# Cross-attention scores from one multiplied projection, x loaded behind four weight matrices, its statistics inside the search rounds

## Chip, core and metric

One core of a Trainium2 chip. The time is device microseconds of one execution; a program of one core has no other core to wait for. Engines: PE (TensorE), DVE (VectorE), ACT (ScalarE), POOL (GpSimd), SP (SyncE, which only issues transfers here).

## The reference, cut to what matters

```
def xattn(h, adj_raw, Wq, Wk, gamma_raw):          # h: ctx_512 (4, 512, 128), adj_raw: layernorm(x)
    Q = (h @ Wq.T) in 4 heads of 32;  K = (h @ Wk.T) in 4 heads of 32
    sim = einsum('bhnd,bhmd->bnm', Q, K) / (sqrt(32) * 4)      # summed over heads: h Wq.T Wk h.T
    threshold = 153rd largest of each row of sim
    A = sigmoid(sim) * (sim >= threshold);  A = (A + A.T) / 2
    gamma = sigmoid(gamma_raw)
    return (1 - gamma) * adj_raw + gamma * A
x = x + xattn(ctx_512, layernorm(x), Wq, Wk, gamma_raw)        # x: (4, 512, 512)
x = x + ffn(layernorm(x), router_w, gate_w, up_w, down_w)      # top 2 of 8 experts, ternary weights
```

The feed-forward part takes gate, up and down matrices of 8 experts (24 matrices of 128 x 4096 elements on chip). Each is scaled by the mean of its absolute values, rounded and clipped to -1, 0, 1.

## The kernel before

The 2048 rows are 16 row tiles of 128, four to each of the four batches. Each engine has one program, written out by hand in the order in which it runs; semaphores join them. An engine's program is strictly in order, so a wait at one instruction holds everything behind it.

**Prelude.** SP loads Wq and Wk (transposed on the host), the router, gamma, then the contexts (`load_ctx`, 256 KB each, two buffers) and x (`load_x`, 1 MB for a batch), with the first weight matrices (`load_weights`, 2 MB each, four stage buffers) among them. PE projects a pair of batches to q and k (L539, L540), ACT copies these out of PSUM (L750, L751), PE multiplies q by k to 128 x 512 tiles of scores (L550), ACT scales them into `sim` (L745). DVE takes row statistics with BN_STATS: `sim_stats` of scores (L963) and `x_stats` of x (L969). From the x statistics come the layernorm coefficients a1 and b1 (L912 to L930, L981 to L983), from the score statistics the two ends of the threshold search.

**Rounds.** The search for the 153rd largest value of each score row takes four rounds (`count`, COUNTS = 4). A round opens with small operations on 128 x 16 tiles (L1004 to L1013), then counts for each of the 16 row tiles how many scores lie above the guess (L1018). Beside the counts, DVE does its part of the weights. In a round three matrices are rounded: one by ACT (L738), two by DVE (L945), and three are clipped by DVE (L951). A fixed table says behind which count each step stands:

```
count({0: lambda: (weight_scales(n + 1), rounded(n + 1)),
       5: lambda: (clip(n + 1), clip(n)),
       8: lambda: (weight_scales(n + 2), rounded(n + 2)),
       12: lambda: clip(n + 2),
       TT - 1: lambda: weight_scales(n + 3)})
```

`weight_scales(g)` (L937, L939) waits for PE's sum (L532) of the absolute values that ACT gathers over a matrix (`magnitude`, L731). `rounded` frees a stage buffer, which SP's next `load_weights` waits for. `rounded(n)` writes one of three buffers `w_out`, and so waits until the matrix rounded three earlier has been stored; POOL issues these stores (L484, 1 MB each) behind the clips. ACT runs two magnitudes and then, for each round, one rounding and three magnitudes, all in order.

**Behind the rounds.** The exact thresholds, the sigmoids, x1 = x + attention through PE, its statistics, the router, the remaining roundings, and then a loop over 39 tiles of routed rows with the experts' matrices (L667, L687), rows gathered and results added by POOL's indirect transfers. A round that misses its target for any row is mended by a slow path (`dve.If(any_bad > 0)`, MAX8 and match_replace), not taken in the profiled execution.

Of the kernel before, what the change touches and what calls it, by code (L numbers as in the profile page):

```python
# [19 lines left out]
P = 128  # L20
EPS = 1e-5
# [32 lines left out]
def build(nc, x, ctxT, wqT, wkT, gamma, routerT, gateT, upT, downT, out):  # L54
    B, N, H = x.shape
    D = wqT.shape[0]
    E = routerT.shape[-1]
    I = gateT.shape[-1]
    RT = N // P
# [39 lines left out]
    with ctx:  # L99
# [3 lines left out]
        def sem(name):  # L103
            return ctx.enter_context(nc.semaphore(name))
# [92 lines left out]
        k_sb = [carve(N) for _ in range(2)]  # L197
        sig = carve(RT * N).rearrange("p (t n) -> p t n", t=RT)
        ctx_sb = [carve(N) for _ in range(2)]
# [12 lines left out]
        below = ctx_sb  # L212
        diag = [v.rearrange("p (t n) -> p t n", t=RT) for v in k_sb]
# [40 lines left out]
        s_ctx_in = [sem(f"ctx_in{u}") for u in range(2)]  # L254
# [4 lines left out]
        s_qk = sem("qk_projected")  # L259
        s_qk_copied = sem("qk_copied")  # L260
# [111 lines left out]
        def _(sp):  # L372
            sp.dma_start(wq_sb[:, :], wqT).then_inc(s_const_in, 16)
            sp.dma_start(wk_sb[:, :], wkT).then_inc(s_const_in, 16)
# [15 lines left out]
            def load_ctx(b):  # L390
                if b >= 2:
                    sp.wait_ge(s_qk, b - 1)
                sp.dma_start(ctx_sb[b % 2], ctxT[b]).then_inc(s_ctx_in[b % 2], 16)

            load_ctx(0)
            load_ctx(1)
            load_x(0)
            load_ctx(2)
            load_ctx(3)
            load_x(1)  # L400
            load_x(2)
            load_weights(0)
            load_x(3)
            load_weights(1)
            for n in range(2, NW):
                load_weights(n)

# [109 lines left out]
        def _(pe):  # L517
# [16 lines left out]

            for pair in range(B // 2):
                for u in range(2):
                    q_bank, k_bank = bank[2 * u], bank[2 * u + 1]
                    pe.wait_ge(s_ctx_in[u], 16 * pair + 16)
                    nc.tensor.matmul(q_bank[:, :], wq_sb[:, :], ctx_sb[u], start=True, stop=True)  # L539
                    nc.tensor.matmul(k_bank[:, :], wk_sb[:, :], ctx_sb[u], start=True, stop=True).then_inc(s_qk, 1)  # L540
                for u in range(2):
                    b = 2 * pair + u
                    pe.wait_ge(s_qk_copied, 2 * b + 2)
                    for t in range(RT):
# [5 lines left out]
                        nc.tensor.matmul(bank[4 + t][:, :], q_sb[u][:, t * P:(t + 1) * P], k_sb[u],  # L550
# [167 lines left out]
        def _(act):  # L718
# [27 lines left out]

            for pair in range(B // 2):
                for u in range(2):
                    act.wait_ge(s_qk, 2 * pair + u + 1)
# [644 lines left out]
```

## Time and profile before

| what | us |
|---|---|
| median of 3 runs | 530.86 (526.49 to 532.36) |
| profiled execution, its own time | 524.02 |
| its span | 522.3 |
| PE, DVE, ACT busy | 346.1, 441.4, 355.1 |
| prelude, to the start of the first round | 42.56 |
| four rounds | 42.56 to 132.79 |

The profile is of one execution, and the 1.7 us between span and own time lie outside the recorded instructions. Busy shares are averages over parts with different limits.

### The profile page before, as it was taken

The page shows a single profiled execution, that of the slowest core. Times are in us where ns is not written, and L with a number is a line of the kernel's source. Part 1 is how long each engine was busy: PE and PEld are TensorE (multiplying, and loading weights), DVE is VectorE, ACT ScalarE, POOL GpSimd, SP SyncE. Part 2 cuts the span into 40 slices and gives each one's busy share as a digit, 9 for nine tenths or more (in the row PEclk, how much of TensorE's full clock was granted, in tenths as well). Part 3 has the DMA queues.
Part 4 walks back from the last instruction along what each step waited for, and adds up shares of the span by engine and source line. Part 5 has one row for each costly group of instructions (what it writes and reads, how often), then busy time and mean ns, then how long its engine had stood idle before and what let it go on. Part 6 is the DMA issues. An engine that isn't in the chain of part 4 may idle for free.

```text
span 522.3 us, 7802 instructions
## 1 busy us (share of the span) xinstructions
PE 346.1 (66%) x1940; PEld 193.5 (37%) x1940; DVE 441.4 (85%) x1045; ACT 355.1 (68%) x424; POOL 133.9 (26%) x118
## 2 busy tenths in 40 slices
PE   5920000000288696961358999999999999999970
PEld 2410000000155464751324555444544555555430
DVE  5889997989799999988898888888878888888850
ACT  3689295655785958758646777767767777777740
POOL 6000100000010000000061434445444554554231
PEclk9975555555598888985559999999999999999995
DMA  6999999999949978350419966757765545444323
GB/s 188 379 429 345 380 376 402 408 408 407 398 168 424 418 285 334 105 219 1 164 45 387 337 151 175 163 116 205 212 169 121 85 69 83 70 65 76 44 41 40
DMA packets 24661, 116.10 MB, mean 222 GB/s; under 512 B 2929, under 2 KB 5233, under 8 KB 17713
## 3 DMA queue, kind: packets, MB, share of 16 engines
q1 hardware_dynamic: 12288, 76.74, 38.9%
q0 software_dynamic: 10224, 34.71, 26.9%
q10 hardware_dynamic: 2112, 4.19, 2.2%
q8 instruction: 20, 0.33, 0.3%
q14 instruction: 17, 0.13, 0.1%
HBM read 79.81 MB, written 35.83 MB: 221 GB/s over the span
## 4 chain that ended last, share of the span: by engine, by line
PE 35%; DVE 23%; issue 14%; DMA 13%; ACT 8%; POOL 4%; DVEq 0%; POOLq 0%; SPq 0%; ACTq 0%
PE bank L667 16%; PE bank L687 8%; DMA rounded_weights<-w_out 6%; DVE arena L1018 5%; ACT w_junk L731 3%; DMA arena<-x_in 3%; PE bank L565 3%; DVE w_out L945 3%; POOL arena L493 3%; DVE w_out L951 2%; DMA out<-arena,tile_tokens 2%; PE bank L677 2%; POOL out L501 1%; PE bank L588 1%; PE bank L596 1%
## 5 line engine op out<-in xcount | busy, mean ns | idle before, releaser
L667 PE MATMUL bank<-arena_w,arena 128*128 x624 | 142.9, 383 | 1.5 <-issue 1.3
L501 POOL DMA_INDIRECT out<-arena,tile_tokens x39 | 69.2, 1774 | 119.2 <-DMA out<-arena,tile_tokens 105.9
L731 ACT ACTIVATE w_junk<-arena_w 128x4096 int8<-128x4096 f32 x24 | 86.7, 3612 | 6.5 <-DMA arena_w<-upT_in 5.8
L667 PEld LDWEIGHTS bank<-arena_w,arena 128*128 128x128 bf16 x624 | 60.1, 99 | 68.2 <-issue 5.4
L532 PE MATMUL bank<-abs_part,ones_f 128*128 128x1 f32 (+2 forms) x36 | 9.4, 330 | 102.5 <-DVE wscale L939 58.0
L687 PE MATMUL bank<-arena_w,arena 128*128 x312 | 73.7, 379 | 1.4 <-ACT arena L836 1.3
L826 ACT ACTIVATE arena<-bank 128x512 f32<-128x512 f32 x78 | 46.7, 598 | 39.2 <-PE bank L667 39.2
L1286 DVE TENSOR_TENSOR arena<-bank,arena 128x512 f32<-128x512 f32 x78 | 53.6, 688 | 23.1 <-ACT arena L830 22.9
L493 POOL DMA_INDIRECT arena<-token_rows,tile_tokens x39 | 45.3, 1161 | 83.2 <-DMA token_rows<-arena 63.6
L484 POOL DMA_DIRECT2D rounded_weights<-w_out x18 | 10.3, 576 | 177.6 <-DVE w_out L951 177.4
L1293 DVE TENSOR_REDUCE arena<-arena 128x1 f32<-128x1024 f32 x39 | 47.6, 1220 | 4.0
L830 ACT ACTIVATE arena<-arena 128x512 f32<-128x512 f32 x78 | 49.2, 631 | 2.5
L738 ACT ACTIVATE w_out<-arena_w,wscale 128x4096 int16<-128x4096 f32 x7 | 26.0, 3709 | 34.2 <-DVE wscale L939 34.2
L532 PEld LDWEIGHTS bank<-abs_part,ones_f 128*128 128x128 f32 x36 | 8.2, 284 | 104.8 <-issue 64.9
L1018 DVE TENSOR_SCALAR_CACHE_REDUCE arena<-arena_w,now 128x512 f32<-128x512 f32 x64 | 44.2, 743 | 0.1
L844 ACT ACTIVATE arena<-bank,arena 128x512 f32<-128x512 f32 x39 | 26.8, 687 | 22.7 <-DMA out<-arena,tile_tokens 17.6
L836 ACT COPY arena<-bank 128x1024 bf16<-128x1024 bf16 x39 | 38.8, 995 | 2.1 <-PE bank L677 2.1
L687 PEld LDWEIGHTS bank<-arena_w,arena 128*128 128x128 bf16 x312 | 29.1, 98 | 29.5 <-issue 2.2
L1297 DVE TENSOR_SCALAR arena<-arena 128x1024 f32<-128x1024 f32 x39 | 30.5, 781 | 1.4
L945 DVE TENSOR_SCALAR w_out<-arena_w,wscale 128x4096 int16<-128x4096 f32 x11 | 25.9, 2352 | 5.2 <-DMA rounded_weights<-w_out 4.7
L1300 DVE TENSOR_SCALAR arena<-arena 128x1024 bf16<-128x1024 f32 x39 | 27.1, 696 | 2.2
L565 PE MATMUL bank<-arena 128*128 128x512 f32 x32 | 24.1, 864 | 7.1 <-ACT arena L770 7.1
(218 smaller groups left out, 584.7 us busy)
## 6 DMA issues: line engine op xcount, KB each, us to landing
rounded_weights<-w_out POOLq DMA_DIRECT2D x18, 1024.0 KB, 10.5
arena_w<-gateT_in SPq DMA_DIRECT2D x8, 2048.0 KB, 12.0
arena_w<-upT_in SPq DMA_DIRECT2D x8, 2048.0 KB, 9.9
arena_w<-downT_in SPq DMA_DIRECT2D x8, 2048.0 KB, 12.3
arena_w<-rounded_weights SPq DMA_DIRECT2D x12, 1024.0 KB, 7.5
arena_w<-rounded_weights SPq DMA_DIRECT2D x12, 512.0 KB
arena<-x_in SPq DMA_DIRECT2D x4, 1024.0 KB, 7.4
out<-arena ACTq DMA_DIRECT2D x4, 1024.0 KB, 8.5
```

Of the source, the lines that this page charges most:

```text
L493: pool.indirect_dma_start(xr_f[i % ROWS_AHEAD], None, rows_dram[:, :], bass.IndirectOffsetOnAxis(ap=tile_tokens[:, i:i + 1], axis=0)).then ...
L501: pool.indirect_dma_start(sums[:, :], bass.IndirectOffsetOnAxis(ap=tile_tokens[:, i:i + 1], axis=0), y_sb[i % 2], None, compute_op=ALU.add ...
L565: last = nc.tensor.matmul(bank[2 + t][:, :], diag[b % 2][:, t, :], x_all[:, b * RT + t, :], start=True, stop=False)
L667: last = nc.tensor.matmul(bank[2 * hf + m][:, :], xT[par][:, k, :], slot_w[:, bass.ds(at + (m * WLEN + k * I + hf * 512), 512)], start=(k ...
L687: last = nc.tensor.matmul(bank[6 + par][:, :], aT[par][:, k, :], slot_w[:, bass.ds(at + (2 * WLEN + k * H), H)], start=(k == 0), stop=(k = ...
L731: nc.scalar.activation(w_junk[:, :], stage[stage_of[n]], ACT.Abs, accum_out=abs_part[:, n:n + 1]).then_inc(s_abs, 1)
L826: nc.scalar.activation(relu_sb[hf], bank[2 * hf][:, :], ACT.Relu).then_inc(s_act_order, 1)
L830: nc.scalar.activation(sq_sb[hf], relu_sb[hf], ACT.Square).then_inc(s_sq, 1)
L945: V.tensor_scalar(rounded_int(n), stage[stage_of[n]], wscale[:, n:n + 1], 1.0, ALU.mult, ALU.min).then_inc(s_w8[stage_of[n]], 1)
L1018: chain.note(V.tensor_scalar(junk[i % RT], sim[:, i, :], now[:, 0, i:i + 1], None, ALU.is_gt, ALU.add, accum_out=now[:, 1, i:i + 1]))
L1286: V.tensor_tensor(act_sb[:, hf * 512:(hf + 1) * 512], bank[2 * hf + 1][:, :], sq_sb[hf], ALU.mult).then_inc(s_act, 1)
L1293: chain(V.tensor_reduce(top, act_sb, AX.X, ALU.max, apply_absolute_value=True))
```

## The change

- The host passes Wq and Wk untransposed. PE multiplies them once into a 128 x 128 product (L533 of the changed kernel), ACT copies it over `wq_sb` (L747), and PE waits for that. Each batch then has one projection (q) in place of two; the second operand of the scores is the context itself. The scores are the same expression, multiplied in another order.
- The contexts have four buffers, and all four are loaded one behind the other. They share memory with `below` and `diag`.
- SP issues four weight matrices directly behind the contexts, then x of batches 0 and 1, then matrix 4, x of batch 2, matrix 5, x of batch 3, and the other matrices.
- `x_stats(j)` stands behind the count of tile 10 of round j, the coefficients a1 and b1 behind the count of tile 13 of the last round.

```diff
-            load_ctx(0)
-            load_ctx(1)
+            for b in range(B):
+                load_ctx(b)
+            for n in range(STAGES):
+                load_weights(n)
             load_x(0)
-            load_ctx(2)
-            load_ctx(3)
             load_x(1)
-            load_x(2)
-            load_weights(0)
-            load_x(3)
-            load_weights(1)
-            for n in range(2, NW):
+            for n in range(STAGES, NW):
                 load_weights(n)
+                if n - STAGES + 2 in (2, 3):
+                    load_x(n - STAGES + 2)
...
+            nc.tensor.matmul(bank[3][:, 0:D], wq_sb[:, :], wk_sb[:, :], start=True, stop=True).then_inc(s_product, 1)
+            pe.wait_ge(s_product_copied, 1)
             for pair in range(B // 2):
                 for u in range(2):
-                    q_bank, k_bank = bank[2 * u], bank[2 * u + 1]
-                    pe.wait_ge(s_ctx_in[u], 16 * pair + 16)
-                    nc.tensor.matmul(q_bank[:, :], wq_sb[:, :], ctx_sb[u], start=True, stop=True)
-                    nc.tensor.matmul(k_bank[:, :], wk_sb[:, :], ctx_sb[u], start=True, stop=True).then_inc(s_qk, 1)
+                    b = 2 * pair + u
+                    pe.wait_ge(s_ctx_in[b], 16)
+                    nc.tensor.matmul(bank[b][:, :], wq_sb[:, :], ctx_sb[b], start=True, stop=True).then_inc(s_q, 1)
...
-                        nc.tensor.matmul(bank[4 + t][:, :], q_sb[u][:, t * P:(t + 1) * P], k_sb[u],
+                        nc.tensor.matmul(bank[4 + t][:, :], q_sb[u][:, t * P:(t + 1) * P], ctx_sb[b],
...
+            act.wait_ge(s_product, 1)
+            nc.scalar.copy(wq_sb[:, :], bank[3][:, 0:D]).then_inc(s_product_copied, 1)
...
+                    if b >= 2:
+                        act.wait_ge(s_sim, RT * (b - 1))
+                    nc.scalar.copy(q_sb[u], bank[b][:, :]).then_inc(s_q_copied, 1)
...
-            x_stats(0)
-            sim_stats(0)
-            x_stats(1)
-            sim_stats(1)
-            x_stats(2)
-            sim_stats(2)
-            x_stats(3)
-            chain.settle()
-            mean_var(slice(0, 1))
-            inverse_roots(0, EPS, 3)
... (a1, b1)
-            sim_stats(3)
+            def x_coefficients():
... (the same operations)
+            for b in range(B):
+                sim_stats(b)
             weight_scales(0)
...
+                       10: lambda: x_stats(j),
                        12: lambda: clip(n + 2),
+                       13: x_coefficients if j == COUNTS - 1 else lambda: None,
```

PE in the prelude, from its first matmul to the scores of the last batch. In the row names `arena` holds contexts, q and k. Before:

```order
L523 MATMUL bank<-router_sb,ones_f 128x32
L539 MATMUL bank<-arena,wq_sb 128x512
L540 MATMUL bank<-arena,wk_sb 128x512
L539 MATMUL bank<-arena,wq_sb 128x512
L540 MATMUL bank<-arena,wk_sb 128x512
L550 MATMUL bank<-arena 128x512 x8
```

The same place in the changed kernel:

```order
L521 MATMUL bank<-router_sb,ones_f 128x32
L533 MATMUL bank<-wk_sb,wq_sb 128x128
L539 MATMUL bank<-arena,wq_sb 128x512 x2
L549 MATMUL bank<-arena 128x512 x8
L539 MATMUL bank<-arena,wq_sb 128x512 x2
L549 MATMUL bank<-arena 128x512 x8
```

One 128 x 128 matmul is new, and each pair of batches has two projections of 128 x 512 in place of four.

DVE from its first statistics to the first operations of the score statistics. Here `st<-arena` is BN_STATS of x, `st<-arena_w` that of the scores. Before:

```order
L969 BN_STATS st<-arena 128x6 x4
L963 BN_STATS st<-arena_w 128x6 x4
L969 BN_STATS st<-arena 128x6 x4
L963 BN_STATS st<-arena_w 128x6 x4
L969 BN_STATS st<-arena 128x6 x4
L963 BN_STATS st<-arena_w 128x6 x4
L969 BN_STATS st<-arena 128x6 x4
L912 TENSOR_TENSOR nw<-st 128x16
...
L983 TENSOR_SCALAR b<-nw,g_rest 128x16
L963 BN_STATS st<-arena_w 128x6 x4
L937 TENSOR_SCALAR wmean<-bank 128x1
```

The same place in the changed kernel:

```order
L966 BN_STATS st<-arena_w 128x6 x16
L940 TENSOR_SCALAR wmean<-bank 128x1
L942 RECIPROCAL wscale<-wmean 128x1
L50 ISA
L915 TENSOR_TENSOR nw<-st 128x16
```

Between the score statistics and the first weight scale nothing stands any more; the 16 BN_STATS of x and the 25 small operations are gone from here. They stand in the rounds, of which this is the last, in the changed kernel, from its second rounding on:

```order
L948 TENSOR_SCALAR w_out<-arena_w,wscale 128x4096
L1018 TENSOR_SCALAR arena,now<-arena_w,now 128x512 x2
L972 BN_STATS st<-arena 128x6 x4
L1018 TENSOR_SCALAR arena,now<-arena_w,now 128x512 x2
L954 TENSOR_SCALAR w_out<-w_out 128x4096
L1018 TENSOR_SCALAR arena,now<-arena_w,now 128x512
L915 TENSOR_TENSOR nw<-st 128x16
...
L981 TENSOR_SCALAR b<-nw,g_rest 128x16
L1018 TENSOR_SCALAR arena,now<-arena_w,now 128x512 x2
L940 TENSOR_SCALAR wmean<-bank 128x1
```

Each round holds four BN_STATS of x more than before, the last one the coefficients too.

## Rows read from the trace of the kernel before

**Rows 1.** The page: the span in 40 slices, busy tenths.

```profile
DVE  5889997989799999988898888888878888888850
PEclk9975555555598888985559999999999999999995
DMA  6999999999949978350419966757765545444323
```

**Rows 2.** The chain that ended last, in order of time: start us, us, what.

```profile
11.81 5.75 DMA arena<-x_in
17.57 10.72 DMA arena<-x_in
28.32 2.48 DVE st L969 x4
...
75.38 15.40 DMA rounded_weights<-w_out
...
99.59 14.41 DMA rounded_weights<-w_out
...
134.54 1.35 DVEq L1045
...
145.13 3.58 issue
148.71 3.70 ACT w_junk L731 x2
```

**Rows 3.** Timeline of PE, prelude: start us, us, engine, line, operation.

```profile
5.26 0.64 PE L523 MATMUL bank<-router_sb,ones_f 128*128 128x32 f32 x2 [5.26 <-DMA g_raw<-gamma_in]
6.23 2.08 PE L539 MATMUL bank<-arena,wq_sb 128*128 128x512 f32 x2 [0.34 <-DMA arena<-ctxT_in]
8.10 1.59 PE L540 MATMUL bank<-arena,wk_sb 128*128 128x512 f32 x2
9.53 1.02 PE L539 MATMUL bank<-arena,wq_sb 128*128 128x512 f32 x2
10.39 1.02 PE L540 MATMUL bank<-arena,wk_sb 128*128 128x512 f32 x2
...
21.55 7.03 PE L550 MATMUL bank<-arena 128*128 128x512 f32 x16
```

**Rows 4.** Timeline of ACT, and PE's first weight sum.

```profile
10.21 0.59 ACT L751 COPY arena<-bank 128x512 f32<-128x512 f32 x1
...
29.11 3.61 ACT L731 ACTIVATE w_junk<-arena_w 128x4096 int8<-128x4096 f32 x1
32.86 0.38 PE L532 MATMUL bank<-abs_part,ones_f 128*128 128x1 f32 x2 [4.28 <-ACT w_junk L731]
33.22 3.62 ACT L731 ACTIVATE w_junk<-arena_w 128x4096 int8<-128x4096 f32 x1 [0.41 <-DMA arena_w<-upT_in]
38.33 3.71 ACT L738 ACTIVATE w_out<-arena_w,wscale 128x4096 int16<-128x4096 f32 x1 [1.40 <-DVE wscale L939]
...
235.45 0.31 ACT L812 ACTIVATE w_out<-w_out 128x128 f32<-128x128 f32 x1 [2.87 <-DVE w_out L1159]
```

**Rows 5.** Timeline of DVE, end of the prelude.

```profile
22.34 2.46 DVE L969 BATCH_NORM_STATS2 st<-arena 128x6 f32<-128x512 f32 x4
24.71 2.46 DVE L963 BATCH_NORM_STATS2 st<-arena_w 128x6 f32<-128x512 f32 x4
35.43 0.23 DVE L983 TENSOR_SCALAR b<-nw,g_rest 128x16 f32<-128x16 f32 x1
35.58 2.46 DVE L963 BATCH_NORM_STATS2 st<-arena_w 128x6 f32<-128x512 f32 x4
37.96 0.14 DVE L937 TENSOR_SCALAR wmean<-bank 128x1 f32<-128x1 f32 x1
42.56 0.17 DVE L1004 TENSOR_SCALAR side<-now 128x16 int32<-128x16 f32 x1 [0.21 <-DVE now L995]
```

**Rows 6.** The four rounds as stretches: length, busy (x count), PEclk, DMA share, GB/s.

```profile
42.56:63.90 21.34, 1.14 (x4) 1.00 (x4) 20.94 (x52) 10.50 (x6) 1.59 (x3) 0.50 0.97 364
63.90:85.38 21.48, 1.70 (x6) 1.50 (x6) 20.94 (x52) 14.73 (x7) 1.58 (x3) 0.50 0.99 380
85.38:109.58 24.20, 1.70 (x6) 1.50 (x6) 20.94 (x52) 14.72 (x7) 1.58 (x3) 0.50 1.01 417
109.58:132.79 23.21, 1.70 (x6) 1.51 (x6) 20.93 (x52) 14.73 (x7) 1.59 (x3) 0.50 0.99 400
sum 90.23, PE 6.25 PEld 5.51 DVE 83.75 ACT 54.68 POOL 6.35; mean PE 1.56 PEld 1.38 DVE 20.94 ACT 13.67 POOL 1.59
```

**Rows 7.** Waits of DVE in the rounds: total us, times, longest.

```profile
DVE w_out L945 <- DMA rounded_weights<-w_out: 4.7, 2, 2.8
```

**Rows 8.** Timeline: first loads and stores, the next rounding, one MAX8 pair.

```profile
2.66 0.92 SPq L393 DMA_DIRECT2D arena<-ctxT_in  x2
12.84 0.50 SPq L382 DMA_DIRECT2D arena_w<-gateT_in  x1
42.06 0.33 SPq L382 DMA_DIRECT2D arena_w<-upT_in  x1
53.45 1.06 POOL L484 DMA_DIRECT2D rounded_weights<-w_out  x2 [43.62 <-DVE w_out L951]
66.61 2.35 DVE L945 TENSOR_SCALAR w_out<-arena_w,wscale 128x4096 int16<-128x4096 f32 x1
142.87 1.28 DVE L1105 MAX8 m<-arena 128x8 f32<-128x512 f32 x2
```

**Rows 9.** Transfers in the four rounds together: packets, bytes, queues' shares.

```profile
DMA packets 3194, 35.32 MB, mean 391 GB/s; under 512 B 344, under 2 KB 344, under 8 KB 344
q1 hardware_dynamic: 1638, 23.94, 68.7%
q0 software_dynamic: 1553, 11.35, 30.4%
```

More of the change, by code:

```diff
@@ L51, in restart, with build @@
         self.n = 0
-def build(nc, x, ctxT, wqT, wkT, gamma, routerT, gateT, upT, downT, out):
+def build(nc, x, ctxT, wq, wk, gamma, routerT, gateT, upT, downT, out):
     B, N, H = x.shape
-    D = wqT.shape[0]
+    D = wq.shape[0]
     E = routerT.shape[-1]
@@ L196, in build @@
         q_sb = [carve(N) for _ in range(2)]
-        k_sb = [carve(N) for _ in range(2)]
+        diag_at = [carve(N) for _ in range(2)]
         sig = carve(RT * N).rearrange("p (t n) -> p t n", t=RT)
-        ctx_sb = [carve(N) for _ in range(2)]
+        below = [carve(N) for _ in range(2)]
+        ctx_sb = [*below, *diag_at]
         iota_i = sig[:, 0, 0:E + 1 + TILES + P].bitcast(I32)
@@ L211, in build @@
         sim = arena_w[:, 0:2 * TT * N].bitcast(F32).rearrange("p (t n) -> p t n", t=TT)
-        below = ctx_sb
-        diag = [v.rearrange("p (t n) -> p t n", t=RT) for v in k_sb]
+        diag = [v.rearrange("p (t n) -> p t n", t=RT) for v in diag_at]
         used[0] = 0
@@ L253, in build @@
         s_act_order = sem("act_order")
-        s_ctx_in = [sem(f"ctx_in{u}") for u in range(2)]
+        s_ctx_in = [sem(f"ctx_in{b}") for b in range(B)]
         s_x_in = [sem(f"x_in{u}") for u in range(2)]
@@ L258, in build @@
         s_g_ident = sem("gamma_diagonal")
-        s_qk = sem("qk_projected")
-        s_qk_copied = sem("qk_copied")
+        s_product = sem("projections_multiplied")
+        s_product_copied = sem("projections_product_copied")
+        s_q = sem("q_projected")
+        s_q_copied = sem("q_copied")
         s_sim = sem("sim_ready")
@@ L745, in similarities @@
                     nc.scalar.mul(sim[:, RT * b + t, :], bank[4 + t][:, :], SIM_SCALE).then_inc(s_sim_copied, 1)
+            act.wait_ge(s_product, 1)
+            nc.scalar.copy(wq_sb[:, :], bank[3][:, 0:D]).then_inc(s_product_copied, 1)
             for pair in range(B // 2):
                 for u in range(2):
-                    act.wait_ge(s_qk, 2 * pair + u + 1)
-                    nc.scalar.copy(q_sb[u], bank[2 * u][:, :]).then_inc(s_qk_copied, 1)
-                    nc.scalar.copy(k_sb[u], bank[2 * u + 1][:, :]).then_inc(s_qk_copied, 1)
+                    b = 2 * pair + u
+                    act.wait_ge(s_q, b + 1)
+                    if b >= 2:
+                        act.wait_ge(s_sim, RT * (b - 1))
+                    nc.scalar.copy(q_sb[u], bank[b][:, :]).then_inc(s_q_copied, 1)
                 similarities(2 * pair)
```

25 lines of the change are left out of this document (13 added, 12 removed).

## Prediction

> **What bounds the kernel now.** I read the page's slices first: the change touches only the first quarter of the span, and there DVE and the DMA engines both show 8 or 9 tenths [rows 1]. So two things compete for the bound, and the question is which ends last. The chain of waits answers for the prelude: it runs through the load of x, which lands at 28.3, then through DVE's statistics, one after the other [rows 2]. DVE takes x's last statistics, the coefficients, the last scores' statistics, the first weight scale, and begins round 0 at 42.56 [rows 5]. ACT is ready with the first magnitude and PE with its sum at 33.24, and ACT's first rounding waits for DVE to come round [rows 4].
>
> For the rounds I cut the span at the first small operation of each. They last 21.34, 21.48, 24.20 and 23.21 us, and DVE is busy 20.94 in each [rows 6]. DVE waits 4.7 us in two places, for stores of rounded weights [rows 7]; without them the four take 90.23 - 4.7 = 85.5, or 21.4 each. That is one engine working without a gap. The DMA engines are 97 to 100% busy beside it, at 391 GB/s [rows 6, 9], and show only in those two waits. Behind the rounds the chain goes on through DVE and ACT [rows 2]; work there starts from the end of the last round, so what the rounds' end moves, the total moves.
>
> **Prelude, PE.** Removed: four of eight projections. One costs 0.86 (9.53 to 10.39); the first pair took 3.3 us (6.23 to 9.53), since the first passes are slower [rows 3]. Added ahead of them: a 128 x 128 product and its copy. No row shows this matmul. It lies between the 0.64 of 128 x 32 and the 2.08 of the first 128 x 512 [rows 3]; I take 1.0, nearer the small one. The copy is 0.31 as for a 128 x 128 ACT operation, at most 0.59 [rows 4], with 0.15 for two handovers. From 5.9, after the router sum, this ends at about 7.4. Two projections at the slow price (3.3) end at 10.7, the scores begin near 10.9, against 11.2 before. The second pair saves 2 x 0.86 = 1.7. So the last scores (8 in 7.03 us, from 21.55 before) end about 2.1 earlier, and ACT begins its first magnitude at 27.0 in place of 29.11. Bounds of that gain: 1.5 (product at the dear end) to 2.8 (cheap, and fast projections). The new wait of PE for the copy has only projections behind it, ACT waits with it and has nothing else to do. ACT's new wait for the scores of batch b-1 stands behind the copying of just those scores, and costs nothing.
>
> **Prelude, DVE.** It now has only score statistics, which follow ACT, and is idle until the first weight sum. From the magnitude's start to the sum's end is 33.24 - 29.11 = 4.13 [rows 4], so the scale can be taken at 27.0 + 4.2 = 31.2. From there to round 0 the work is as before, 42.56 - 37.96 = 4.60 [rows 5]. Round 0 begins at 35.8: **6.8 us earlier**.
>
> **Rounds, DVE.** Added: 16 BN_STATS. Four take 24.71 - 22.34 = 2.37 start to start [rows 5], so 4 x 2.37 = 9.5. The coefficients: from the end of the last x statistics (28.32 + 2.37 = 30.69) to the next BN_STATS at 35.58 is 4.9 [rows 2, 5]; their waits for their own results are inside. Nothing hides either, since DVE has no other gaps. **14.4 us added**. In the prelude these operations cost only part of that, because DVE was waiting for x, scores and weight sums among them.
>
> **Stores.** A store issued behind the clips at 53.45 to 53.97 is needed by the rounding at 66.6 [rows 8], a slack of 12.6; the two that stalled DVE took 15.40 and 14.41 [rows 2]. The BN_STATS stand between, so the slack becomes 15.0. The 4.7 us of waits shrink to about 0.4. Against that, x of batches 2 and 3 (2.1 MB, 5.4 us at 391 GB/s [rows 9]) now stands in the load queue of round 0. Its stores landed soon before; if they take 15.4 too, that is another 0.4. I take **0.5 left in place of 4.7**, with 0 and 5 as bounds.
>
> This row has a rule beside it. Two stores are 2.1 MB, so 15.4 us is 136 GB/s, about a third of the 391 GB/s, and the store queue's share of engine time is 30.4% [rows 9]: loads queued beside stores slow them but don't stop them. The Trainium skill, "DMA: Bandwidth & Descriptors", section on queues, rings and completion order, says each DMA engine takes turns between its queues packet by packet. With equal turns in bytes a pair would take 2.1 MB at half of 391 GB/s, 10.7 us, and the waits would be gone: 0.5 us better than my sum. The trace shows a smaller share, and I go by it.
>
> **Loads.** The first weight load goes from 12.84 to behind four context issues of 0.46 each from 2.66, near 4.6 us [rows 8]. The four end near 28 and x of batches 0 and 1 near 34; they are needed at 35.8 + 16 = 52 in round 0. Matrix 4 waits for ACT's first rounding. This stands behind the second magnitude (27.0 + 2 x 3.7 = 34.4) and ends at 38.1, where it ended at 42.06 [rows 8]. Queued behind that wait on SP is x of batch 2, wanted only in round 2. All covered. Without the cover DVE would wait in the middle of a round, microsecond for microsecond. In all 37.4 MB must move in 100 us of rounds, 374 GB/s, under the 391 seen.
>
> **Sum.** -6.8 (earlier start) + 14.4 (DVE work) - 4.7 + 0.5 (stores) = **+3.4 us**. On the profiled execution: 524.02 + 3.4 = 527.4. That execution is 6.8 below the median of the runs, so I put the same difference on the median: 530.86 + 3.4 = **534.3**, or 0.6% slower. A measurement of this kernel can tell about 1% (5.3 us) from no change. Own range of this case: prelude -0.7 to +0.6, stores -0.5 to +1, and 2 for the medians: 531 to 537.
>
> **Rivals.**
> 1. *Store starvation, slower.* The load queue of round 0 holds matrix 4, x 2, matrix 5, x 3 (6.3 MB) where it held 4.2. If stores then get a quarter of 391 GB/s instead of a third, a pair takes 2.1 MB / 98 = 21 us, against 15 of slack: 6 us at the start of round 1, none later. It decides from a landing of 17 us up, which makes the whole +5.3. For it: 15.4 has been seen with only one load ahead. Against: these loads are issued by 41, some 6 us before the stores at 47. Time: 534.3 + 5.5 = 539.8.
> 2. *Transfers set the end, not DVE.* If the timed executions differ from the profiled one by 6.8 us of waits for transfers in the rounds, then DVE's extra work fills those waits: 3 x 2.4 of slack. Then -6.8 + 14.4 - 7.2 = +0.4. At best the end follows the stream of weights alone: first load 8.2 earlier, less 5.4 for x put among them, -2.8. Time 528 to 531.3. A gain over 1% needs also x's place in the queue free, -8.2: 522.7. For it: DMA at 97 to 100%. Against: DVE's 20.94 of 21.4 in rounds 0 and 1 [rows 6].
> 3. *The slow path.* The scores are rounded otherwise, and a row could miss its target. One tile costs 20 MAX8 of 0.6 [rows 8] and as many replacements at the same price at least: +24, 558. Nothing in the trace speaks for it; differences in the last digits seldom move a count by one, and four are allowed.
>
> **Chances.** Forecast 0.64, rival 1 0.14, rival 2 0.20 (0.07 of it faster by over 1%), rival 3 0.02. Of the forecast, about 0.1 lies beyond +5.3 through the spread of medians. So slower by over 1% 0.25, within 1% 0.68, faster 0.07. Range 528 to 540: from rival 2's better end to rival 1, leaving out rival 3 and the transfer case below 528.
>
> **What the changed profile would show.** Round 0 starts at 35 to 36.5; ACT's first magnitude near 27 and DVE idle some 4 us ahead of its first weight scale. Rounds of about 23.8, the last near 28.6, DVE busy 23.3 in each of the first three; the last round ends near 136.2. Waits for stores under 1 us in all. Behind the rounds every row 3.4 later and nothing else new. I am wrong if round 0 starts before 34 or after 37.5, if rounds last over 25 (stores, or x not landed), if BN_STATS in the rounds costs other than 0.6 each, or if the stage behind the rounds changes its length.

## The result, and the profile after

The changed kernel takes **532.24 us**, the median of 4 runs (528.99 to 535.50). The kernel before, run beside it, took 528.67 (4 runs, 524.47 to 532.36). The ratio is **1.0108, 95% interval [1.0057, 1.0159]**: a small loss, not far above the spread of single runs. A second set of 9 runs gave 1.0087 [1.0053, 1.0121], so the loss is real. The ratios leave out executions in a slower state, such as one of 559.32 us (of `merged_swapped`) at a granted clock of 0.74 where the others had 0.82. The medians differ by 3.6 us, the ratio says 5.7, and the two profiled executions differ by 7.7 (531.74 against 524.02; spans 530.0 and 522.3). Most of the work below is to say which parts of these 7.7 belong to the change.

The page's slices answer to [rows 1]. DVE's first three slices have become 4, 7 and 6 tenths (5, 8 and 8 before), and DMA dips to 6 in the third. From there to the tenth slice DVE stands at 7 to 9, where it had 8 or 9, and DMA at 8 or 9, where it had 9.

```profile
DVE  4769997999799999978988888888868888888850
DMA  7969999989649979260327975767676445434333
```

The chain of waits in order of time answers to [rows 2]; columns are start us, length us, what. Before, it went through the load of x and x's statistics. Now no x stands in it ahead of the rounds: it goes through PE's passes and ACT, a piece of DVE, and in round 1 into one store of rounded weights.

```profile
6.05 0.60 PE bank L533 x2
6.67 0.27 ACT wq_sb L747
6.99 3.69 PE bank L539 x4
...
19.26 6.96 PE bank L549 x16
...
26.85 3.60 ACT w_junk L730 x2
...
71.16 18.23 DMA rounded_weights<-w_out
```

**Prelude.** PE's timeline answers to [rows 3]. The product of the two matrices (L533) is the first row, the first two projections (of contexts) the second; the scores begin at 10.52 and 19.10, where the last began at 21.55.

```profile
5.86 0.78 PE L533 MATMUL bank<-wk_sb,wq_sb 128*128 128x128 f32 x2
6.99 3.69 PE L539 MATMUL bank<-arena,wq_sb 128*128 128x512 f32 x4 [0.35 <-ACT wq_sb L747]
...
19.10 7.11 PE L549 MATMUL bank<-arena 128*128 128x512 f32 x16
```

ACT's and DVE's timelines answer to [rows 4, 5]. ACT starts its first magnitude at 26.74. DVE sits idle 3.34 us for the weight sum, and reaches round 0 at 35.96 in place of 42.56.

```profile
26.74 3.61 ACT L730 ACTIVATE w_junk<-arena_w 128x4096 int8<-128x4096 f32 x1
```

```profile
30.92 0.16 DVE L940 TENSOR_SCALAR wmean<-bank 128x1 f32<-128x1 f32 x1 [3.34 <-PE bank L530]
...
35.96 0.17 DVE L1004 TENSOR_SCALAR side<-now 128x16 int32<-128x16 f32 x1 [0.64 <-DVE now L995]
...
52.46 2.47 DVE L972 BATCH_NORM_STATS2 st<-arena 128x6 f32<-128x512 f32 x4
```

**Rounds.** The four stretches answer to [rows 6], columns as there. Rounds 0 and 1 are DVE's 23.3 us of work and 0.4 to 0.5 of small gaps. Round 2 is 3.2 us longer than round 1, and the wait for a store of rounded weights, which answers to [rows 7], says why. The last round holds the coefficients.

```profile
35.96:59.68 23.72, 1.15 (x4) 1.00 (x4) 23.32 (x57) 12.91 (x7) 1.60 (x3) 0.50 0.88 341
59.68:83.53 23.85, 1.74 (x6) 1.51 (x6) 23.31 (x56) 14.73 (x7) 1.58 (x3) 0.50 1.02 431
83.53:110.56 27.03, 1.70 (x6) 1.50 (x6) 23.32 (x56) 14.73 (x7) 1.58 (x3) 0.50 1.01 408
110.56:139.17 28.61, 1.71 (x6) 1.51 (x6) 27.36 (x81) 14.73 (x7) 1.58 (x3) 0.50 0.92 366
```

```profile
DVE w_out L948 <- DMA rounded_weights<-w_out: 3.3, 1, 3.3
```

The issues on SP's queue answer to [rows 8]. Weight load 9, the last row, was issued at 75.10 and landed at 89.2. The store that DVE waited for was issued at 71.16, 3.9 us before it, and landed at 89.4, together with it.

```profile
37.87 0.34 SPq L384 DMA_DIRECT2D arena_w<-upT_in  x1
38.26 0.43 SPq L389 DMA_DIRECT2D arena<-x_in  x1
...
75.10 0.33 SPq L384 DMA_DIRECT2D arena_w<-gateT_in  x1
```

The transfers of the four rounds together answer to [rows 9]: the same rate, 386 GB/s against 391, with 4.5 MB more to move in 13 us more. Of these, 2.1 MB are x; the rest is 1.2 MB each of a weight load and a store that the end of round 3 cut off before and no longer does.

```profile
DMA packets 4506, 39.87 MB, mean 386 GB/s; under 512 B 407, under 2 KB 407, under 8 KB 1431
q1 hardware_dynamic: 2784, 27.26, 66.4%
q0 software_dynamic: 1718, 12.58, 29.1%
```

**The difference, added up.** Start of round 0: -6.60. Sixteen BN_STATS at 2.38 for four: +9.5. Coefficients: +4.9. Store waits: 4.7 gone, 3.3 come. That is +6.4; the rounds end at 139.17 in place of 132.79, +6.4. Behind them the span is 390.8 against 389.5, **+1.3**. Matched row by row, this is a sum of three: 0.8 less at its start, where DVE is idle 1.4 in place of 2.2 ahead of L1084 for no cause that the profile shows, about 1.4 more at one place some 30 us after the rounds, and 0.7 more behind that. At the one place PE is busy throughout in both kernels, and the granted clock, third number from the right, is 1.00 before and 0.88 after.

```profile
169.50:175.40 5.90, 5.90 (x39) 4.85 (x37) 5.90 (x7) 2.19 (x4) 0.00 (x0) 0.88 1.03 435
```

```profile
163.50:168.40 4.90, 4.90 (x36) 3.84 (x34) 4.90 (x7) 2.23 (x4) 0.00 (x0) 1.00 0.97 411
```

The first fence is the changed kernel, the second the kernel before. Nearly the same work lasts 5.9 us in the first and 4.9 in the second (the first begins 0.4 us earlier in it). Before, the clock stood at its level of 2.4 GHz for the whole stretch. In the changed kernel it read 0.50, the level of 1.2 GHz, until about 171, and 1.00 behind that. In the 11.5 us ahead of the stretch, with PE busy 7.8 of them in both, the mean was 0.76 after and 0.85 before. This does not belong to the change: in a second profiled execution of the same changed kernel (`changed_again`, below) the mean ahead was 0.85 and the clock stood at 1.00 through this work, as before.

### The profile page after: what moved, and what is told of

The parts are those of the page before. It is cut to its first block, busy times and chain, and to the rows that moved or that the text cites. A ratio compares the mean times of both kernels' runs of the same rounds, so it can differ in the third digit from the quotient of the medians.

```text
span 530.0 us, 7790 instructions
## 1 busy us (share of the span) xinstructions
PE 344.7 (65%) x1934; PEld 193.9 (37%) x1934; DVE 441.3 (83%) x1045; ACT 353.7 (67%) x421; POOL 132.7 (25%) x118
## 4 chain that ended last, share of the span: by engine, by line
PE 46%; DVE 25%; issue 8%; DMA 8%; ACT 8%; POOL 2%; POOLq 0%; DVEq 0%; SPq 0%; ACTq 0%
PE bank L666 20%; PE bank L686 10%; DVE arena L1018 7%; ACT w_junk L730 4%; DMA rounded_weights<-w_out 3%; PE bank L564 3%; DVE w_out L948 3%; PE bank L676 3%; PE bank L549 3%; DMA out<-arena,tile_tokens 3%; DVE w_out L954 2%; PE bank L587 2%; DVE st L972 1%; PE bank L650 1%; PE bank L595 1%
## 5 line engine op out<-in xcount | busy, mean ns | idle before, releaser
L847 ACT ACTIVATE arena<-bank,arena 128x512 f32<-128x512 f32 x39 | 26.8, 687 | 18.2 <-DMA out<-arena,tile_tokens 12.9
L564 PE MATMUL bank<-arena 128*128 128x512 f32 x32 | 23.7, 851 | 7.1 <-ACT arena L773 7.1
## 6 DMA issues: line engine op xcount, KB each, us to landing
rounded_weights<-w_out POOLq DMA_DIRECT2D x18, 1024.0 KB, 11.1
```

Source lines behind the costliest of these rows:

```text
L564: last = nc.tensor.matmul(bank[2 + t][:, :], diag[b % 2][:, t, :], x_all[:, b * RT + t, :], start=True, stop=False)
```

## The experiments

Ten more runs: nine other kernels, and the changed one again. Each ratio is taken against runs of the kernel before beside it, with its 95% interval. It is no quotient of the medians, and the two can lie apart: for x_later the medians give 1.0033, for merged_swapped 0.9971, for stats_in_prelude 0.9944. A difference of under 1% between two ratios is therefore not read here.

| kernel | ratio | median us (runs) | round 0 starts | rounds end | DVE waits for stores | behind the rounds | of it, loop over tiles |
|---|---|---|---|---|---|---|---|
| before (profile) | 1 | 528.67 (4) | 42.56 | 132.79 | 4.7 | 389.5 | 221.3 |
| changed (profile) | 1.0108 [1.0057, 1.0159] | 532.24 (4) | 35.96 | 139.17 | 3.3 | 390.8 | 221.3 |
| changed_again | 1.0087 [1.0053, 1.0121] | 531.60 (9) | 36.23 | 138.68 | 2.5 | 388.3 | 221.4 |
| x_together | 1.0084 [1.0042, 1.0125] | 532.20 (10) | 36.18 | 137.48 | 1.4 | 390.8 | 224.4 |
| stats_in_prelude | 0.9879 [0.9765, 0.9992] | 524.61 (4) | 40.55 | 129.27 | 3.1 | 393.0 | 227.3 |
| no_x_stats | 0.9886 [0.9795, 0.9977] | 522.77 (4) | 35.19 | 127.12 | 6.4 | 394.9 | 227.0 |
| two_projections | 1.0136 [1.0051, 1.0221] | 537.00 (4) | 39.46 | 142.64 | 3.2 | 393.5 | 226.8 |
| merged_coefficients | 0.9868 [0.9814, 0.9922] | 522.09 (6) | 37.27 | 128.46 | 5.6 | 393.6 | 224.6 |
| x_later | 1.0152 [1.0079, 1.0225] | 531.69 (10) | 36.84 | 140.55 | 3.8 | 394.0 | 227.4 |
| x_last | 1.0057 [1.0022, 1.0091] | 530.99 (9) | 36.50 | 140.15 | 3.7 | 389.9 | 223.3 |
| stores_swapped | 1.0109 [1.0071, 1.0147] | 533.79 (4) | 36.04 | 137.62 | 0 | 393.7 | 225.1 |
| merged_swapped | 1.0045 [0.9996, 1.0094] | 526.67 (12) | 38.48 | 127.21 | 0 | 397.7 | 224.3 |

Times within the span are of one profiled execution each. The loop over the 39 routed tiles, in which no kernel was edited, spreads by 6 us (first to last tile). So the mechanisms are read at the rounds' end, and the ratio is left to say what a kernel is worth.

### The changed kernel without x's statistics: no_x_stats

The layernorm of x is left out of its result; a1 and b1 are set to constants ahead of the rounds.

```
+            chain.note(V.memset(a1[:, :], 1.7))
+            chain.note(V.memset(b1[:, :], -0.5))
...
-                       10: lambda: x_stats(j),
...
-                       13: x_coefficients if j == COUNTS - 1 else lambda: None,
```

> The changed kernel without the 16 BN_STATS of x and without the 25 small operations for a1 and b1; both are set to constants, so the layernorm of x is left out of the result. It measures the price of that work in the rounds. Theory A (DVE bound, and the work gives stores more time): round 0 starts at 36.0, rounds last 21.4 plus store waits, which grow from 3.3 to about 9 because the slack of a pair of stores falls from 15 to 12.6 while they take up to 18; the rounds end near 130.5, 8.8 ahead of the changed kernel. Theory B (pure DVE sum, waits unchanged): 14.4 ahead, end at 124.9. Theory C (transfers alone set the end): end within 2 us of 139.3.

Its rounds go back to DVE's 20.9 of work, near the length before [rows 6]: 21.33, 21.59, 27.53, 21.48. Rounds 1 and 2, same columns:

```profile
56.52:78.11 21.59, 1.73 (x6) 1.50 (x6) 20.94 (x53) 14.73 (x7) 1.59 (x3) 0.50 1.02 430
78.11:105.64 27.53, 1.70 (x6) 1.50 (x6) 20.92 (x52) 14.73 (x7) 1.59 (x3) 0.50 1.01 430
```

```profile
DVE w_out L948 <- DMA rounded_weights<-w_out: 6.4, 2, 6.2
```

The end came 12.1 earlier than in the changed kernel: 14.4 of DVE's work gone and 0.8 from the start, less 3.1 of waits. So x's statistics cost on DVE what they were said to, and they also covered store waits: with 12.6 of slack (15.0 less the four BN_STATS) the same slow store, 18.7 us here, stalls 6.2 in place of 3.3. The end of 127.1 lies between theory A (130.5, 9 of waits) and theory B (124.9, no more waits). The transfers did not set the end, or it would have stayed; they did claim a fifth of the saving.

### The product kept, x's statistics back in the prelude: stats_in_prelude

In short:

```
-            for n in range(STAGES):
-                load_weights(n)
             load_x(0); load_x(1)
+            load_x(2); load_weights(0); load_x(3)
...
+            x_stats(0); sim_stats(0); x_stats(1); sim_stats(1)
+            x_stats(2); sim_stats(2); x_stats(3); x_coefficients(); sim_stats(3)
```

> The multiplied projection and the four context buffers are kept; x is loaded ahead of the weights again (x 0, 1, 2, matrix 0, x 3, then the other matrices), its statistics and coefficients stand in the prelude where they stood before the change. Theory A (DVE's sum of work decides): DVE has 32 BN_STATS (19.2 us) and 4.9 of coefficients from about 9.8 on, gives 34.5 for the last score statistics and starts round 0 at 39.1, against 42.56 before and 35.96 changed. Rounds last 21.4 with store waits of about 4.7 in all, as before the change; they end near 129.3, 3.5 us ahead of the kernel before and 10 ahead of the changed one; time about 0.7% under the kernel before. Theory B (transfers set the end of the rounds, so an earlier start only turns into store waits): the rounds end at 132 to 133 as before the change, with 8 us of store waits.

The rounds end at 129.27 (theory A: 129.3, from a start 1.5 us earlier and 1.6 more of store waits than came). The ratio is 0.9879, and its interval only just leaves out 1. Its profiled execution is as long as that of the kernel before, 522.3, since the loop over tiles took 6.0 more. Its chain shows what the prelude holds, from x's landing on DVE without a gap. Its columns are start us, length us, what; the last line is the last scores' statistics.

```profile
4.55 7.51 DMA arena<-x_in
12.09 2.47 DVE st L971 x4
...
26.43 2.38 DVE st L971 x4
33.66 2.38 DVE st L965 x4
```

With x landing at 12, the prelude has become DVE's own work, 16 BN_STATS of x, 16 of scores, and two chains of small operations. Round 0 starts 2.0 before the kernel before and 4.6 behind the changed one. So moving the x work into the rounds bought 4.6 us at the front and cost 14.4 behind.

### The changed kernel with two projections again: two_projections

```
-            nc.tensor.matmul(bank[3][:, 0:D], wq_sb[:, :], wk_sb[:, :], ...)
...
+                    nc.tensor.matmul(bank[2 * u][:, :], wq_sb[:, :], ctx_sb[b], ...)
+                    nc.tensor.matmul(bank[2 * u + 1][:, :], wk_sb[:, :], ctx_sb[b], ...)
```

> The changed kernel with both projections per batch as before (k goes to the first rounding buffer, unused then), no product; load order, context buffers and places of the statistics as changed. It prices the multiplied projection alone. Theory A: ACT's first magnitude starts about 2 us later (28.7 in place of 26.74) and round 0 too (37.9); everything behind follows, rounds end near 141.2, time +2 us on the changed kernel. Theory B (the start hangs on the weight sum through something other than PE's matmuls): round 0 within 0.5 us of 35.96, time unchanged.

```profile
6.30 2.08 PE L538 MATMUL bank<-arena,wq_sb 128*128 128x512 f32 x2 [0.35 <-DMA arena<-ctxT_in]
...
11.32 1.02 PE L539 MATMUL bank<-arena,wk_sb 128*128 128x512 f32 x2
12.18 1.02 PE L549 MATMUL bank<-w_out,arena 128*128 128x512 f32 x2
```

The scores start at 12.18 in place of 10.52, round 0 at 39.46, 3.5 later, and the rounds end 3.5 later, where 2 was expected. About 0.9 of this belongs to the execution: in the kernel before, with the same four projections, the second and third took 1.59 and 1.02 in place of 1.91 and 1.61, and the scores started at 11.24. Against that kernel the product's worth is the 2.4 us by which the first magnitude came earlier. The rest of the earlier start, 4.2 of 6.6, is x's statistics out of the way; two_projections, which keeps only that part, still starts round 0 3.1 before the kernel before.

### Where x stands in the load queue: x_together, x_later, x_last

The store that landed late stands behind loads, so three kernels move x of batches 2 and 3: directly behind x 0 and 1; behind weights 6 and 9; behind weights 10 and 13. In short:

```
x_together:  for b in range(B): load_x(b)        # all before load 4
x_later:     if n in (6, 9): load_x(n // 3)
x_last:      if n in (10, 13): load_x((n - 4) // 3)
```

> The changed kernel with x of batches 2 and 3 loaded directly behind x of batches 0 and 1, and no longer behind weight matrices 4 and 5. In the changed kernel the DMA engines are nearly idle from 33 to 38 us (86 GB/s), so these 2.1 MB can move there. Round 0 starts at 36.0 in either theory. Theory A (the 3.3 us wait of round 2 comes from x standing among the loads of round 0, which delays stores later on): the wait falls below 0.7, the rounds end near 136.5 in place of 139.3, the time is 3 us under the changed kernel's. Theory B (the wait comes from the DMA engines being full at the pace of the rounds, wherever x stands): the wait stays at 2 to 4 us and the end within 1 us of 139.3.

> The changed kernel with x of batch 2 loaded behind weight matrix 6 and x of batch 3 behind matrix 9, in place of 4 and 5. The three kernels that have x behind matrices 4 and 5 show 18.1 to 18.7 us for the second store of round 1, three with x elsewhere 15.0 to 15.6. Theory A (a store's landing grows with the bytes of loads and stores that are already queued): 1 MB less is queued when that store is issued, so it lands after 15.5 to 16.5 us and the wait falls from 3.3 to about 1; the pair of round 2 goes from 9.7 up to about 12.5, inside its slack of 15; the rounds end near 137. Theory B (it is a matter of which load stands next in the queue, not of bytes): landing stays at 18 or the wait moves whole to round 2; end near 139.3.

> The changed kernel with x of batch 2 loaded behind matrix 10 and x of batch 3 behind matrix 13, as late as the statistics in rounds 2 and 3 allow. x_later has shown that bytes queued before a store are not the whole measure: loads issued behind it share the engines with it too, and x of batch 3 was issued 4 us behind the second store of round 1. Theory A2 (that store lands when the traffic of both queues since round 0 has been moved): with no x before 88 us it lands in 15 to 16 us, the wait of round 2 falls below 1; the pair of round 2 now meets x and takes 13 to 15 us, within its slack or little over. Rounds end near 136.5, 2.8 ahead of the changed kernel. Theory B (the total of transfers is one budget, and x costs its 5 us wherever it stands inside the rounds): the wait only moves, end within 1 us of 139.3.

DVE waited 1.4 us for stores in x_together, 3.8 in x_later and 3.7 in x_last; the row of x_together:

```profile
DVE w_out L946 <- DMA rounded_weights<-w_out: 1.4, 2, 0.9
```

In the chain of x_last, the second store of round 1 now landed in 15.7, and the second one of round 2 took 17.9:

```profile
71.70 15.71 DMA rounded_weights<-w_out
...
96.20 17.93 DMA rounded_weights<-w_out
```

x_later missed: the store of round 1 still took 18.1, as long as in the changed kernel. It does not rule out a neighbour in the queue, since x of batch 2 had landed by 68.0, before the store, but x of batch 3 was issued at 76.4, while the store was under way. x_last moved the wait to round 3 and didn't remove it. Only x_together lowered it, and there x is moved in the stretch around the start of the rounds in which the changed kernel moves little (33 to 38 us: DMA busy 23%, 86 GB/s; in x_together it is full, 366 GB/s). The end came 1.7 earlier, between the two theories, and the ratio, 1.0084, can't be told from the changed kernel's.

What the store's time does follow in all these kernels is how far the load queue is behind. Weight load 8 is issued some 6 us ahead of the stores of round 1:

| kernel | load 8, issue to landing | second store of round 1 |
|---|---|---|
| x_together | 12.3 | 15.0 |
| before | 12.9 | 15.4 |
| stats_in_prelude | 13.2 | 15.6 |
| x_last | 13.2 | 15.7 |
| merged_coefficients | 15.0 | 17.1 |
| x_later | 15.3 | 18.1 |
| changed_again | 16.2 | 17.4 |
| changed | 16.8 | 18.2 |
| two_projections | 16.9 | 18.1 |
| no_x_stats | 19.6 | 18.7 |

In the changed kernel x was no longer in flight in round 1 (the last of it landed at 62.0), but the weight loads behind it had not caught up: load 6, issued at 51.2, landed at 69.3, in x_together at 62.7. So x need not stand beside a store; 2.1 MB more in the rounds' traffic cost a wait in one round or another. The table shows that the two times go together; no experiment varied the one alone. It is not x alone either: merged_coefficients has no x in its rounds, but starts them 5.3 us before the kernel before, and its load 8 and its store are slower than there. (The profiled execution of x_later, 536.24 us, was among the two longest of its ten; the ratio of 1.0152 isn't explained by its rounds' end.)

### The order of the stores: stores_swapped

The pair is n by ACT and n+1 by DVE. DVE's wait is for the second, so the two issues on GpSimd's queue are exchanged.

```
-            for n in range(KEPT):
+            pairs = sum(([m + 1, m, m + 2] for m in range(0, PER_ROUND * COUNTS, PER_ROUND)), [])
+            for n in pairs + list(range(PER_ROUND * COUNTS, KEPT)):
```

> The changed kernel with one edit on GpSimd: of the two stores that are issued together in each round, the one whose buffer DVE needs at the start of the next round goes first, the one whose buffer ACT needs goes second. No byte and no instruction more or less. First stores of a pair have landed in 6 to 12 us, second ones in 10 to 18, against a slack of 15 for DVE. Theory A (DVE's wait is for the second store of a pair): DVE's 3.3 us wait is gone, ACT waits up to 6 us for its rounding instead, where it has 5 to 10 us idle in each round; rounds end near 136.0, time 3.3 us under the changed kernel's. Theory B (bandwidth alone: the rounds cannot be shorter than their transfers): the wait shows elsewhere on DVE (clip or weight scales waiting on ACT), end within 1 us of 139.3.

DVE's waits for stores are gone, and the rounds end at 137.62, 1.6 earlier than in the changed kernel, which is half of the 3.3. ACT, which had no wait for a store in the changed kernel, waits for the other store of the pair in exchange: 27.5 us in all, up to 11.1 at once, and in one round the weight sum that hangs on ACT comes 1.0 too late for DVE. The rows below are ACT's and DVE's waits; of DVE's 4.4, 3.3 are the idle stretch of the prelude. The ratio stayed at 1.0109, with 3.8 us more in the loop over tiles than in the changed kernel's profile.

```profile
ACT w_out L738 <- DMA rounded_weights<-w_out: 27.5, 3, 11.1
```

```profile
DVE wmean L941 <- PE bank L531: 4.4, 2, 3.3
```

The expectation of a full 3.2 to 3.3 missed by half.

### The best of the parts: merged_coefficients and merged_swapped

stats_in_prelude with the x and score coefficients computed in one chain of 128 x 32 operations in place of two chains of 128 x 16:

```
+            both = slice(0, 2)
+            mean_var(both)
...
+            for r in range(3):
+                chain(V.tensor_tensor(t, y, y, ALU.mult))
+                chain(V.tensor_tensor(t, t, v, ALU.mult))
...
```

> As stats_in_prelude (x loaded ahead of most weights, its statistics in the prelude, one projection), but the small operations for x's coefficients and for the scores' search ends are done on both halves at once, 128 x 32 elements, so that the 4.9 us chain of small operations for x falls away from DVE and one Newton step (0.8 us) and a few single operations are added to the other chain. Theory A (DVE's sum decides the start and the rounds follow from it): the last score statistics end near 31.2 in place of 36.0, round 0 starts near 37.0 in place of 40.55, rounds of 21.4 with 3 to 5 us of store waits end near 126.5, 6 us ahead of the kernel before; the time is 1.0 to 1.3% under the kernel before if the part behind the rounds is as long as there. Theory B (transfers set the end): end at 129 or later, with 6 us or more of store waits.

```profile
26.98 3.61 ACT w_junk L729 x2
30.63 0.40 PE bank L529 x2
31.05 0.17 DVE wmean L939
```

Round 0 starts at 37.27, 3.3 earlier than in stats_in_prelude, and the chain (rows above) runs through PE and ACT again, as in the changed kernel. Of these 3.3 us, 2.5 came back as store waits (5.6 against 3.1), and the rounds end at 128.46. The ratio is **0.9868 [0.9814, 0.9922]**: faster than both kernels, not told apart from stats_in_prelude. The end is nearer theory B (129 or later) than theory A (126.5), and here too the profiled execution, 522.1 long, is no shorter than that of the kernel before.

merged_swapped adds the exchanged stores to it, to see whether those 5.6 us can be had.

> merged_coefficients with the same swap of stores. Its store waits were 5.6 us. Theory A: they fall below 1, rounds of 21.4 end near 123.5 in place of 128.5, 9 us ahead of the kernel before; the time 1.7 to 2.2% under the kernel before. Theory B (bandwidth): four rounds move 37.8 MB, at 420 GB/s 90 us, so from 37.3 on the end cannot lie before about 127, and ACT or DVE waits for loads instead.

```profile
DVE wmean L940 <- PE bank L530: 7.2, 3, 4.9
DVE w_out L954 <- ACT w_out L737: 1.8, 1, 1.8
```

```profile
ACT w_out L737 <- DMA rounded_weights<-w_out: 22.3, 3, 11.9
...
ACT w_junk L730 <- DMA arena_w<-upT_in: 7.2, 3, 3.2
```

In the rounds half of it can be had: they last 88.7 in place of 91.2, with 1.0 of waits for a weight sum and 1.8 for ACT's rounding in place of 5.6 for stores. (The end comes only 1.3 earlier, at 127.21, since PE's first scores took 7.90 in place of 6.98 and round 0 began at 38.48.) But the longest wait of the first fence, 4.9, stands behind the rounds. It is for the weight sum of the first weight matrix there. Its row in PE's timeline of merged_coefficients and then in that of merged_swapped:

```profile
137.52 0.55 PE L529 MATMUL bank<-abs_part,ones_f 128*128 128x2 f32 x2 [7.80 <-ACT w_junk L729]
```

```profile
142.89 0.56 PE L530 MATMUL bank<-abs_part,ones_f 128*128 128x2 f32 x2 [14.42 <-ACT w_junk L730]
```

ACT, held by its stores, gave its buffers back later, and so the loads of weights 10 and 16 were issued at 92.6 and 139.1 in place of 85.2 and 133.7. What the rounds won, the stage behind lost more than once over: it is 5.4 us late there, and the span is 2.8 longer. The ratio, 1.0045, points the same way, but its distance from 0.9868 is more than these microseconds explain, and the medians of the two sets give 0.9971. Stores and loads together fill the DMA engines in the rounds (busy 95%, 379 GB/s; without the exchange 392), and an exchange of who waits created no time here.

### Once more: changed_again

> The changed kernel once more, beside the others on the same chip. All theories: round 0 at 36.0 (0.9 later at most), rounds of 23.7, 23.9, 27 and 28.7, one store wait of 3 to 3.5 us, rounds end at 139 to 140.5. The part behind the rounds (390.7 in the first profile) may differ by up to 6 us, as the loop over the routed tiles took 221.3 to 227.4 us in the profiles so far, without regard to the edit.

The same kernel in another profiled execution: round 0 at 36.23, store wait 2.5 in the same round, end 138.68, 388.3 behind it. The wait lies below the 3 to 3.5 expected, and the end 0.3 before the expected range. So the store's wait repeats within 0.8, and the part behind the rounds moves by 2.5 without any edit. The 1.3 that the changed kernel's first profile had more there is within what executions differ by, and its largest piece, the late rise of the clock, is absent here.

**What moves the part behind the rounds.** The loop over the tiles takes 221.3 us in the profiles of before and after and 227.3 in stats_in_prelude, where nothing in it was edited. Waits in that stretch, of the changed kernel and then of stats_in_prelude:

```profile
ACT arena L847 <- DMA out<-arena,tile_tokens: 12.9, 9, 4.1
```

```profile
ACT arena L846 <- DMA out<-arena,tile_tokens: 23.3, 13, 6.7
```

ACT waits for the scatter of an earlier tile to land, 10 us more there; one wait of 6.7, at the 16th tile, makes an interval between tiles of 11.0 where most are 5.85. The same wait at the same tile stands in no_x_stats, two_projections and x_later, the other three with 227, and in none of those with 221 to 225. The two executions of the changed kernel agree here, 221.3 and 221.4. Whether the kernel or the execution decides stays open; no experiment varied it.

## Why the prediction was right, and where it missed

- **The bound.** Right. DVE works with gaps of no more than 0.6 us in all in each of rounds 0 and 1, before and after, and no_x_stats shows that its work and not the transfers sets their length.
- **Prelude on PE.** Right. The product took 0.78 and its copy 0.27, for 1.0 and 0.31; the first magnitude came at 26.74 for 27.0. two_projections gave 3.5 us back, 0.9 of it slower first passes of its own execution.
- **Start of round 0.** 6.6 earlier for 6.8. The magnitude came 0.26 before its forecast, but the stretch from the first scale to the round took 5.04 in place of 4.60, since DVE was idle 0.64 in place of 0.21 ahead of the first operation of the round. What that longer idle stretch is stays open; it is 0.2 again in no_x_stats.
- **BN_STATS and coefficients.** Right: 2.38 for four and 4.9; rounds of 23.7 and 23.9 for 23.8, the last 28.6 for 28.6. no_x_stats took the 14.4 out again.
- **Loads.** Right in that x, the four weights and matrix 4 were all in time: matrix 4 was issued at 37.87 (38.1), x 0 and 1 landed at 32.4 and 34.9 (34), and no wait of DVE in the rounds is for a load. The 37.4 MB forecast for the rounds were 39.87.
- **Stores. This step failed in its size:** "0.5 left in place of 4.7", and 3.3 were left, inside the bounds of 0 to 5. The slack was right, 15.0 (DVE reached the wait at 86.1, the store had gone at 71.16), so 18.2 less 15.0 is the whole wait. What failed is "if they take 15.4 too": the longest landing of the kernel before was taken as the longest of the kernel after. The longer rounds gave each store more time, and with 2.1 MB more to carry in them the stores also used more. By the prediction's own signs this was more than a size: it had "waits for stores under 1 us", it called rounds over 25 a sign of being wrong (round 2 lasted 27.0), and it let rival 1 decide from a landing of 17 us up.
- **Rival 1, store starvation.** It named loads in the queue that slow stores, and put 6 us at the start of round 1; 3.3 came, a round later, and the pair of round 0 landed in 12.5. The text against it pointed at the loads' issue by 41, but issued is not moved: matrix 5 landed at 54.8 and x of batch 3 at 62.0, and the stores issued at 46.9 and 47.4 landed at 56.8 and 59.9 among them. What was behind was still behind in round 1, and the stores there bore it.
- **Equal turns.** The prediction took equal turns in bytes, 10.7 us for a pair, and dropped the rule since the trace showed a smaller share. The Trainium skill ("DMA: Bandwidth & Descriptors", queues, rings and completion order) puts the turns by packet. In [rows 9] a packet of the load queue carries 23.94 MB / 1638 = 14.6 KB on average and one of the store queue 11.35 MB / 1553 = 7.3 KB. With a packet each in turn the stores get a third of the bytes, 130 of 391 GB/s, and a pair takes an estimated 16.1 us, near the 15.4 seen. While the slow pair of the changed kernel was under way (70.64 to 89.4) the load queue moved 354 packets and the store queue 399, which agrees too. The store queue moved 3.0 MB in that time: the pair, and most of the single store issued at 81.54.
- **Rival 2, transfers set the end.** Wrong for this kernel: no_x_stats moved the end by 12 us. Once the DVE work is as small as in merged_coefficients they look like the next limit: merged_swapped took the store waits away and won 2.5 of 5.6 us in the rounds.
- **Sum.** +3.4 forecast at the rounds' end, +6.4 measured: 2.8 are the stores, 0.2 the start. "Behind the rounds every row 3.4 later and nothing else new" held up to 1.3, which changed_again showed to be the spread of executions.
- **The number.** 534.3 forecast, 532.24 measured, and in medians +3.6 for +3.4. That closeness is in part luck: the steps were 3 us off, the ratio says 1.1%, and the rounds' end came 1.2% of the span later. The ratio stands just above the forecast of "within 1%", with 1% inside its interval, and it agrees with what the sum with the right store term gives (3.4 + 2.8 = 6.2 us, 1.2%).

## What to carry to other kernels

Work taken off the critical path of one stage costs its full price in a stage where its engine has no gap: 4.6 us won at the front, 14.4 paid behind; ask first whether the x work could stay and the other part of the change be kept alone (it could, and the two versions that do so, stats_in_prelude and merged_coefficients, have the lowest ratios of the complete kernels). When DMA is busy throughout, don't carry a transfer's longest time over from the old profile: count the bytes that must move and the time that they have, and let the latest transfer grow when loads fall behind. Where loads and stores fill the DMA engines, a wait that is moved comes back half or whole at another place, as in x_last, stores_swapped and merged_swapped. Bytes moved into an idle stretch, as in x_together, took some of it away.

## What the runs showed of the hardware

- **A store issued ahead of a load can land with it.** In round 1 of the changed kernel: 71.16 to 89.4 for the store, 75.1 to 89.2 for weight load 9. It was no rule: in round 2 the store landed at 107.9 and the load issued 4 us behind it at 112.4.
- **A store is slow when the load queue is behind.** The second store of round 1 took 15.0 us where load 8 had landed in 12.3, and 18.7 where it took 19.6; the other eight rows of the table above lie between them.
- **The order of two stores in a queue decides whom they delay.** Exchanged, the first of round 1 landed in 12.7 and the second in 17.7, for 11.6 and 18.2. In the rounds behind it the exchanged pairs were slower, 18.9 and 19.3 for the second store in place of 9.7 and 15.5.
- **Small dependent operations on DVE cost 0.21 us each at both widths measured.** 128 x 16 in stats_in_prelude's chain (31.00, 31.20, 31.41) and 128 x 32 in merged_coefficients' (33.78, 34.00, 34.23) step by 0.21 and 0.22. That is why one chain for both halves could start round 0 3.3 us earlier.
- **A loop of identical tiles varied by 6 us between profiles of kernels that don't differ in it** (221.3 to 227.4), in ACT's waits for the scattered stores of the output.
- **The moment at which TensorE's granted clock rises differs between executions of one kernel.** At the same work behind the rounds it was 0.50 until about 171 in one execution of the changed kernel, and 1.00 throughout in another. Against the kernel before, the first shift cost about 1.4 us.
